# Layer 2's first expert matrices: fetched per tile from DRAM in place of a copy by VectorE

## The edit

Layer 2's tiles get the first matrix with its bias by a DMA from the kernel's input in DRAM (`w1_in`), 264 KB a tile, straight to its place. SyncE issues it, in the loop that also issues the tile's rows and ahead of them, once the place is free. TensorE waits for a semaphore of that DMA, and VectorE's copy is left to layer 1. `WALL` is still loaded in full.

```diff
-COPIED = (WCOLS[0], W1COLS[1])
+COPIED = WCOLS[0]
...
+        WRS = (wr0, wr1, wr2)
...
                     if i == EARLY:
                         sp.wait_ge(tables_ready, 3)
                         stored_groups(EARLY_GROUP + 1, len(GROUPS))
+                    if i >= 3:
+                        sp.wait_ge(gelu_done, a.g - 2)
+                        sp.wait_ge(h_done, Tile(1, i - 3).hb + a.banks)
+                    else:
+                        sp.wait_ge(hl_done, 2 * PAIRS)
+                        sp.wait_ge(w_loaded, 16 * E)
+                    w = sp.value_load(TBL[0:1, 1, i:i + 1], min_val=0, max_val=(E - 1) * WCOLS[1])
+                    sp.dma_start(WR[:, a.t, 0:W1COLS[1]], w1_in[:, bass.ds(w, W1COLS[1])]).then_inc(WRS[a.t], 16)
                     sp.wait_ge(xg_t, a.g - 2)
                     sp.wait_ge(meta, before(i - 2))
                     r = sp.value_load(TBL[0:1, 0, i:i + 1], min_val=0, max_val=(E - 1) * REG + T)
...
                         pe.wait_ge(xg_kept, a.g + 1)
-                        pe.wait_ge(w_kept, a.g + 1)
+                        if layer == 0:
+                            pe.wait_ge(w_kept, a.g + 1)
+                        else:
+                            pe.wait_ge(WRS[a.t], 16 * len(range(a.t, a.g + 1, 3)) - 16 * len(range(a.t, TILES[0], 3)))
...
                         r = columns[a.i] = dve.value_load(TBL[0:1, 1, a.i:a.i + 1], min_val=0, max_val=(E - 1) * W)
-                        if a.i >= 3 and layer == 0:
-                            dve.wait_ge(y_done, a.g - 2)
-                        elif a.i >= 3:
-                            dve.wait_ge(gelu_done, a.g - 2)
-                            dve.wait_ge(h_done, Tile(layer, a.i - 3).hb + a.banks)
-                        V.tensor_copy(WR[:, a.t, 0:COPIED[layer]], WALL[:, bass.ds(r, COPIED[layer])]).then_inc(w_kept, 1)
+                        if layer == 0:
+                            if a.i >= 3:
+                                dve.wait_ge(y_done, a.g - 2)
+                            V.tensor_copy(WR[:, a.t, 0:COPIED], WALL[:, bass.ds(r, COPIED)]).then_inc(w_kept, 1)
```

More of the change, by code:

```diff
@@ L324, in program @@
          xg_t, xg_kept, h_done, gelu_done, y_done, y_kept, sc0, sc1, sc2, sc3, sc4, sc5, sc6, sc7, yl0, yl1, yl2, yl3, xa0, xa1, xa2, xa3, xa4, xa5, so0, so1, so2, so3, yg0, yg1, yg2, yg3, yg4, yg5, yg6, yg7, combined, stored,
-         settled, g_shift, g_exp, g_mask, g_rank, g_read, g_sum, g_slot, g_weight, scat0, scat1, scat2, scat3, scat4, scat5, totals, order_ready, order_t, ordered, yl4, yl5, summed, picked, y_scaled) = (
+         settled, g_shift, g_exp, g_mask, g_rank, g_read, g_sum, g_slot, g_weight, scat0, scat1, scat2, scat3, scat4, scat5, totals, order_ready, order_t, ordered, yl4, yl5, summed, picked, y_scaled, wr0, wr1, wr2) = (
             ctx.enter_context(nc.semaphore(n)) for n in """loaded x_first x_second rest_loaded x_loaded experts_loaded cx0 cx1 x_stats x_rstd x_norm front_t
@@ L331, in program @@
             meta xg_t xg_kept h_done gelu_done y_done y_kept sc0 sc1 sc2 sc3 sc4 sc5 sc6 sc7 yl0 yl1 yl2 yl3 xa0 xa1 xa2 xa3 xa4 xa5 so0 so1 so2 so3 yg0 yg1 yg2 yg3 yg4 yg5 yg6 yg7 combined stored settled
-            g_shift g_exp g_mask g_rank g_read g_sum g_slot g_weight scat0 scat1 scat2 scat3 scat4 scat5 totals order_ready order_t ordered yl4 yl5 summed picked y_scaled""".split())
+            g_shift g_exp g_mask g_rank g_read g_sum g_slot g_weight scat0 scat1 scat2 scat3 scat4 scat5 totals order_ready order_t ordered yl4 yl5 summed picked y_scaled wr0 wr1 wr2""".split())
         WRITTEN, SPREAD = (written0, written1), (spread0, spread1)
```

## The computation

```python
def _L1_ffn_ref(x, gate_w, w1, b1, w2, b2):        # HIDDEN_DIM = 512, NUM_EXPERTS = 8, TOP_K = 2
    logits = xt @ gate_w.T
    probs = jax.nn.softmax(logits, axis=-1)
    top_w, top_i = jax.lax.top_k(probs, TOP_K)
    top_w = top_w / (top_w.sum(axis=-1, keepdims=True) + 1e-09)
    h = jnp.einsum('td,ndh->tnh', xt, w1) + b1
    h = jax.nn.gelu(h, approximate=False)
    out_all = jnp.einsum('tnh,nhd->tnd', h, w2) + b2
    sel = jnp.take_along_axis(out_all, top_i[:, :, None], axis=1)
    out = (sel * top_w[:, :, None]).sum(axis=1)
...
x = x + jnp.tanh(g_ffn[1]) * _L1_ffn_ref(_layernorm(x, axis=-1), ...)
```

## Where the time went without the edit

| | |
|---|---|
| median of 3 runs | 690.59 us |
| the profiled execution, its own time | 689.35 us |
| its span in the profile | 687.7 us |
| mean granted TensorE clock | 0.912 |
| busy: TensorE, VectorE, ScalarE, GpSimd | 551.5, 487.0, 382.9, 307.6 us |
| L1801, VectorE's copy of the first matrix (both layers) | 78 times, 34.2 us |
| L1190 and L1212, TensorE (both layers) | 99.7 and 76.3 us |

### One profiled run, no edit

One profiled execution on the slowest core, in us unless ns is written; L12 is line 12 of the kernel. 1 busy time (PEld: TensorE's weight loads), 2 busy tenths in 40 slices (PEclk: granted clock), 3 DMA queues, 4 the chain that ended last, 5 costly groups with the idle time before them and its releaser, 6 DMA issues.

```text
span 687.7 us, 17399 instructions
## 1 busy us (share of the span) xinstructions
PE 551.5 (80%) x5751; PEld 451.2 (66%) x5751; DVE 487.0 (71%) x1575; ACT 382.9 (56%) x940; POOL 307.6 (45%) x431
## 2 busy tenths in 40 slices
PE   6889999999861105987689998999878979999991
PEld 4757777776550005977566676767547979999991
DVE  5889898987528895552599999999967654436432
ACT  2167777777743202551136676777657756767660
POOL 5512322320210006773765222756675777555552
PEclk9799999999985555999779999999979999999996
DMA  5344444443001001443445555634112222255432
GB/s 171 93 138 136 119 132 142 124 130 103 18 24 63 1 0 44 108 108 72 128 131 168 150 176 148 201 89 133 59 52 74 84 87 83 82 164 163 132 104 89
DMA packets 99864, 72.59 MB, mean 106 GB/s; under 512 B 13272, under 2 KB 93272, under 8 KB 99752
## 3 DMA queue, kind: packets, MB, share of 16 engines
q1 hardware_dynamic: 88496, 53.64, 27.0%
q0 software_dynamic: 6816, 14.10, 7.2%
q10 hardware_dynamic: 4464, 3.73, 1.9%
HBM read 42.14 MB, written 29.85 MB: 105 GB/s over the span
## 4 chain that ended last, share of the span: by engine, by line
PE 47%; DVE 21%; issue 10%; DMA 7%; ACT 7%; POOL 6%; SPq 1%; POOLq 0%; DVEq 0%; ACTq 0%
PE bank L1190 9%; PE bank L1212 8%; PE bank L896 7%; DVE MX L1396 6%; PE bank L1058 6%; PE bank L934 5%; PE bank L917 5%; POOL dispatched L644 3%; DMA PT<-normed,LIST 2%; DVE PT L1708 2%; POOL PT L672 2%; ACT OT L781 2%; PE bank L1020 2%; ACT XT_HL_WR L761 2%; PE bank L1204 1%
## 5 line engine op out<-in xcount | busy, mean ns | idle before, releaser
L728 ACT ACTIVATE PT<-bank 128x512 f32<-128x512 f32 x256 | 152.1, 598 | 95.2 <-PE bank L917 93.6
L1396 DVE TENSOR_REDUCE MX<-bank 128x4 f32<-128x512 f32 x256 | 172.8, 680 | 21.5 <-PE bank L934 19.7
L934 PE MATMUL bank<-KS,QS_N 96*128 96x128 f16 x1024 | 102.9, 224 | 13.2 <-DMA KS<-spread 7.4
L934 PEld LDWEIGHTS bank<-KS,QS_N 96*128 96x128 f16 x1024 | 76.2, 102 | 36.1 <-DVE MX L1396 10.8
L1190 PE MATMUL bank<-XGT,XT_HL_WR 128*128 128x256 f32 (+1 forms) x468 | 99.7, 350 | 0.2 <-issue 0.2
L688 POOL DMA_INDIRECT returned<-PT,META_ROW x78 | 77.3, 991 | 49.5 <-ACT PT L877 33.0
L917 PE MATMUL bank<-QS_N,KS 98*128 98x512 f16 x256 | 98.0, 387 | 1.1 <-DMA QS_N<-MH 0.7
L1190 PEld LDWEIGHTS bank<-XGT,XT_HL_WR 128*128 128x128 f32 x468 | 78.4, 195 | 6.5 <-issue 0.4
L644 POOL DMA_INDIRECT dispatched<-N,SLOT x64 | 63.8, 996 | 33.9 <-DVE N L1336 14.4
L1212 PEld LDWEIGHTS bank<-WALL,HT 128*128 128x128 f32 x624 | 75.5, 192 | 4.1 <-issue 2.2
L1212 PE MATMUL bank<-WALL,HT 128*128 x624 | 76.3, 275 | 1.2 <-DVE PT L1826 1.1
(11 more groups left out here) (244 smaller groups left out, 1022.4 us busy)
## 6 DMA issues: line engine op xcount, KB each, us to landing
spread<-XT_HL_WR SPq DMA_DIRECT2D x96, 128.0 KB
QS_N<-spread SPq DMA_DIRECT2D x128, 48.0 KB
KS<-spread SPq DMA_DIRECT2D x32, 192.0 KB
PT<-dispatched SPq DMA_DIRECT2D x39, 132.0 KB
WALL<-in_w SPq DMA_DIRECT2D x8, 578.0 KB
CT<-in_ctx SPq DMA_DIRECT2D x32, 128.0 KB, 2.9
returned<-PT SPq DMA_DIRECT2D x39, 64.0 KB, 2.1
WALL<-in_w ACTq DMA_DIRECT2D x8, 256.0 KB, 2.9
```

The lines of the kernel that those rows point to most:

```text
L728: nc.scalar.activation(PT[:, c, 4 * g:4 * g + 4, :].rearrange("p j q -> p (j q)"), ST[i % 2][:, :], ACT.Exp, scale=SCALE[layer]).then_inc( ...
L934: last = nc.tensor.matmul(MB[i % 2][:, j * P:(j + 1) * P], QS[0:96, m.r, J * g + j, c * P:(c + 1) * P], KS[0:96, m.r, g, c * P:(c + 1) * P ...
L1396: V.tensor_reduce(out=MX[:, m.u, 2 * J * g + c:2 * J * (g + 1):2], in_=MB[i % 2][:, :].rearrange("p (j k) -> p j k", j=J), op=ALU.max, axi ...
```

## Timing with the edit

Change in run time: +2.8%.

With the change the kernel takes 708.83 us (median, 705.03 to 715.82), against 689.98 us for the kernel before in runs taken with it: 1.028 times as long, with a 95% interval of 1.0238 to 1.0322, or some 19 us more. The ratios in this document are worked out from the fast runs, and differ in the third or fourth decimal from the quotients of the medians. The profiled execution took 701.98 us, with a span of 700.1 us.

The account below looks back on a forecast made before the run. TensorE was taken to bound layer 2's expert stage. Losses of 2.5 + 1.5 + 1.5 us at fetches and 1 us at the late tokens, less 0.5 in the first tiles, made 6 us: 696.5 us, between 689.5 and 706.

Parts of the forecast that it names:

- VectorE's copies buy next to nothing: Layer 2's expert stage: removing 39 x 0.43 = 17 us of VectorE copies takes next to nothing from the path.
- Late rows: SyncE's order in layer 2's tiles: rows stand behind the matrix and its gelu wait, leaving 4.48 us instead of about 8.
- 4.2 of 4.48 us: in the steady tiles it just fits.: Steady tiles: register loads, issues and landing take 4.2 of the 4.48 us between gelu's end and the rows' transpose.
- two register loads and two issues (estimated at 0.9 us): SyncE's work between tile i-3's gelu and the rows' landing: estimated at 0.9 us of the 4.48 us left.
- The term for the landing: Steady tiles: the 264 KB matrix and the rows of half its size behind it land in an estimated 3.3 us.
- The first tiles: Start of layer 2's tiles, where VectorE has more to do: perhaps 0.5 us saved.
- The fetches of results: Three places among the tiles with 384 KB transfers ahead in the queue: late rows cost 2.5, 1.5 and 1.5 us.
- The late tokens: Where SyncE has waited for the dispatched tokens, ahead of the late tiles: 1 us lost.

## Review

### Why the prediction was wrong

The prediction was 696.5 us, between 689.5 and 706; measured were 708.83. The direction and the main mechanism were right, the size was a third of what came: 6 us were forecast, and 19 us came.

The main cause of the loss is that the rows of each tile come late. SyncE issues its DMAs in one order. In it the new DMA of a tile's matrix stands ahead of the load of the tile's rows, and it waits until the tile three places before has had its gelu. With the same transfers but the rows issued first, the kernel took 690.41 us in place of 708.83.

- **VectorE's copies buy next to nothing: right in the total.** 17 us of copies left VectorE, and with the rows issued ahead of the matrix, all else as changed, the kernel took 690.41 us against 689.11 before: not faster. At one place the relief does seem to pay. The tile that waits for the late tokens, with the next, took 8.6 us in that kernel, against 10.8 in the kernel before.
- **Late rows: right.** TensorE bounds this stage, one tile each 3.73 us. In the changed kernel it waits for a tile's rows 13 times, 14.8 us in all, and for matrices not once. Keeping VectorE's copy and only delaying the rows until the gelu leaves 688.84 us, no loss. The rows straight after that wait, with the matrices loaded behind them, cost 6.3 us (695.42). A matrix of an eighth of the bytes in front of the rows costs 10.3 us (699.43), the full matrix 19.
- **What failed: "4.2 of 4.48 us: in the steady tiles it just fits."** That sum set the way from a gelu's end to the landed rows against the time until their transposes. Its term for "two register loads and two issues (estimated at 0.9 us)" was mis-sized. From the gelu's end to the start of the rows' issue pass 1.88 us (578.05 to 579.93): 0.72 until the matrix is issued and 1.16 from there to the rows. The term for the landing was 0.4 too large: 3.3 us were estimated, and the transposes started 2.9 us after the rows' issue. Together that makes 4.79 us, 0.3 more than there was, where 0.3 to spare was forecast. The 30 intervals apart from the start, the late tokens and two fetches, put at no loss but for one further fetch, lost 4.7 us. Thirteen of them, with neither fetch nor store near, lost 2.3 (50.8 us in place of 48.5), and with the matrix cut to an eighth 0.7.
- **The first tiles: wrong in sign.** The prediction gave 0.5 us back there; they lost 4.2 us. The fourth tile's rows could until then be asked for before any gelu had ended. Behind the first matrix that waits for a gelu they keep TensorE waiting for 3.17 us. The wait alone is not it: the first four intervals took 12.9 us with only the wait added, 12.8 with the rows between wait and matrix, 15.8 behind the small matrix and 17.1 behind the full one, against 12.9 before.
- **The fetches of results: right in kind, too small.** 5.5 us were forecast at three of them. They cost 7.8 us: 3.1 at the one with two groups, 0.9 and 3.8 at the others.
- **The late tokens: right in size by luck.** 1 us was forecast, because SyncE would ask for these rows later, and 1.4 us came, but as a sum of three. The tile that waits took 6.69 us, against 4.82 with the rows issued first: 1.9 us for the late order. Without VectorE's copies those 4.82 us are 2.2 less than the 7.02 before. And the next tile took 5.47 us in place of 3.78, at a granted clock of 0.69: 1.7 us.
- **The clock was left out.** After three stalls the granted clock of the next tile was 0.72, 0.69 and 0.69 rather than 1.00, and such a tile took 5.5 to 5.7 us (before, these three intervals took 4.62, 3.78 and 3.74). That is 4.5 us of the 17.2 that the stage lost in the profiled executions, and part of the sums above. After a fourth stall, of 2.95 us, the clock stayed at 1.00. The mean says that part of each tile ran at 1.2 GHz and the rest at 2.4 GHz. The Trainium skill, "TensorE: Matmul & The Clock Gate", Part 1, has it so, with two levels set by how busy the array has been; the matmuls at 3.19 against 1.89 us for the same eight agree.

### What to carry to other kernels

A transfer put at the head of an in-order issue queue delays everything behind it by its wait, its issue and its bytes: ask for each later one how much time is left between its new issue and its use, in the steady state, at the start of the pipeline, and where large transfers pass. Put what is needed first first: here the same transfers in the other order cost 1.3 us in place of 19. When an engine that does not bound the stage is relieved, little can be won (here 2.2 us at one place, nothing in the total), and every new wait is a risk.

### What the runs showed of the hardware

Between two DMAs that SyncE issues one after the other without reading a register, 0.42 to 0.45 us pass (615.51 to 615.96 and 616.79 to 617.21 in the change). With two semaphore waits that are long fulfilled and the load of a run-time address ahead of the second it was 1.16 us, of which the issue itself is 0.33. The matrix's bytes added only 0.4 us to the rows' median landing (2.2 us behind 32 KB, 2.6 behind 258 KB; 2.1 with the rows ahead of the matrix). Behind four transfers of 384 KB the slowest landing rose to 6.2 us, in the kernel with the rows between wait and matrix. The Trainium skill, "DMA: Bandwidth & Descriptors", section "Queues, rings and completion order", says that each DMA engine takes the descriptors of one issuing engine's ring in order; the rows, which came later the more stood in front of them, agree.
